# Looking up the eighth of nine small tables by matmul, not by gather, for the first pair of tiles

## The edit

Table 7 leaves the list `EXTRA`. Pair 0 looks it up, as the eighth of its lookups, and gathers table 8 alone; the table is loaded behind the first seven, before the ids of the other tiles, and is split as the seventh, ahead of table 0.

```diff
-EXTRA = [7, 8]
+EXTRA = [8]
 FIRST = [("look", 0), ("look", 1), ("turn", 0), ("look", 2), ("turn", 1), ("look", 3), ("turn", 2), ("look", 4),
-         ("turn", 3), ("look", 5), ("turn", 4), ("look", 6), ("extra", 0)]
+         ("turn", 3), ("look", 5), ("turn", 4), ("look", 6), ("look", 7), ("extra", 0)]
...
@@ ScalarE
             split_table(6)
             move_look(0, 6, True)
+            split_table(7)
+            move_look(0, 7, True)
             move_extra(0)
             place(0, True)
-            fill(0, 1, SECOND[0:6], True, True)
-            split_table(7)
-            fill(0, 1, SECOND[6:10], True, True)
+            fill(0, 1, SECOND[0:10], True, True)
             split_table(8)
             fill(0, 1, SECOND[10:], True, True)
             move_extra(1)
...
@@ VectorE
             mark(0, 6, True)
             split_table(5)
+            mark(0, 7, True)
+            split_table(6)
             mark(1, 0, False)
-            split_table(6)
-            for k in range(1, 7):
+            split_table(7)
+            for k in range(1, 8):
                 mark(1, k, False)
-            split_table(7)
-            mark(1, 7, False)
             split_table(8)
             mark(1, 8, False)
```

## What the kernel has to compute

```python
# B = 2048 samples, 26 tables of 1000 to 125000 rows of 128 floats
e = jnp.stack([tbl_0[ids[:, 0]], tbl_1[ids[:, 1]], ..., tbl_25[ids[:, 25]]], axis=1)
sd = jnp.einsum('bfd,bd->bf', e, dense)
ss = jnp.einsum('bfd,bgd->bfg', e, e)
iu, ju = jnp.triu_indices(26, k=1)
z = jnp.concatenate([dense, sd, ss[:, iu, ju]], axis=1)
h = jnp.concatenate([z, dense], axis=1)
h = jnp.maximum(h @ W_top1 + b_top1, 0.0)
h = jnp.maximum(h @ W_top2 + b_top2, 0.0)
y = h @ W_top3
```

## Baseline

| | |
|---|---|
| time, median of 3 runs | 374.69 us (373.35 to 375.02) |
| the profiled execution: time, span | 372.48 us, 370.7 us |
| TensorE busy | 342.7 us (92%) |
| GpSimd busy | 263.6 us (71%) |
| VectorE busy | 229.9 us (62%) |
| ScalarE busy | 153.4 us (41%) |
| chain that ended last | TensorE 82%, VectorE 11%, issue 5% |

### One profiled run, no edit

One profiled execution on the slowest core, in us unless ns is written; L12 is line 12 of the kernel. 1 busy time (PEld: TensorE's weight loads), 2 busy tenths in 40 slices (PEclk: granted clock), 3 DMA queues, 4 the chain that ended last, 5 costly groups with the idle time before them and its releaser, 6 DMA issues.

```text
span 370.7 us, 14819 instructions
## 1 busy us (share of the span) xinstructions
PE 342.7 (92%) x6458; PEld 319.8 (86%) x6458; DVE 229.9 (62%) x133; ACT 153.4 (41%) x393; POOL 263.6 (71%) x286
## 2 busy tenths in 40 slices
PE   1877997899999999999999999999999999999986
PEld 1766897789998899989998899988999889988885
DVE  5696999197934699076870968527892569503330
ACT  1688272236323453155422454233532444324713
POOL 6777777777777777777777777777777777777500
PEclk9999999999999999999999999999999999999999
DMA  6993478222322323223232222222222222222100
GB/s 172 268 218 86 121 201 248 53 80 73 73 74 61 78 65 77 65 57 77 74 74 58 68 74 71 78 57 72 68 73 64 57 56 57 54 52 53 52 5 0
DMA packets 23718, 31.17 MB, mean 84 GB/s; under 512 B 6722, under 2 KB 17746, under 8 KB 23692
## 3 DMA queue, kind: packets, MB, share of 16 engines
q0 software_dynamic: 8896, 18.24, 19.3%
q1 hardware_dynamic: 14764, 12.55, 13.1%
q10 hardware_dynamic: 32, 0.01, 0.0%
HBM read 30.77 MB, written 0.01 MB: 83 GB/s over the span
## 4 chain that ended last, share of the span: by engine, by line
PE 82%; DVE 11%; issue 5%; DMA 1%; ACT 1%; SPq 0%; DVEq 0%
PE psT L673 33%; PE psG L735 13%; PE psM L768 12%; PE psT L697 8%; PE psM L781 8%; DVE hot L570 8%; PE psM L759 3%; PE psM L789 2%; DVE low L585 2%; PE psM L748 1%; DMA ids_here<-picks 1%; PE psT L768 1%; DVE gram L596 0%; ACT high L385 0%; ACT psM L384 0%
## 5 line engine op out<-in xcount | busy, mean ns | idle before, releaser
L348 POOL DMA_INDIRECT rows<-tbl,idx x272 | 257.0, 945 | 83.6 <-issue 80.8
L570 DVE TENSOR_TENSOR hot<-ids_here,psR 125x2048 fp32r<-125x2048 int16 (+1 forms) x69 | 166.6, 2445 | 13.3 <-PE psT L673 8.7
L596 DVE STREAM_TRANSPOSE gram<-psG 128x864 f32<-128x864 f32 (+1 forms) x32 | 43.3, 1434 | 112.1 <-PE psG L735 112.0
L673 PE MATMUL psT<-hot,high 125*128 125x256 f32 x586 | 85.5, 289 | 7.8 <-DVE low L585 5.9
L673 PEld LDWEIGHTS psT<-hot,high 125*128 125x128 f32 x586 | 74.4, 189 | 11.1 <-issue 5.1
L673 PE MATMUL psT<-hot,low 125*128 125x256 f32 x586 | 81.4, 282 | 0.0
L673 PEld LDWEIGHTS psT<-hot,low 125*128 125x128 f32 x586 | 74.9, 188 | 0.0
L418 ACT COPY emb<-psT 128x128 f32<-128x128 f32 x69 | 28.0, 406 | 95.2 <-PE psT L673 86.5
L735 PE MATMUL psG<-emb 128*27 128x27 f32 x4096 | 53.6, 193 | 6.5 <-issue 2.2
L735 PEld LDWEIGHTS psG<-emb 128*27 128x27 f32 x4096 | 44.2, 104 | 16.4 <-issue 10.6
L428 ACT COPY emb<-psT 128x512 f32<-128x512 f32 (+1 forms) x80 | 43.5, 556 | 17.0 <-PE psT L697 17.0
(11 more groups left out here) (41 smaller groups left out, 132.6 us busy)
## 6 DMA issues: line engine op xcount, KB each, us to landing
ids_here<-picks SPq DMA_DIRECT2D x69, 64.0 KB
rows<-tbl,idx POOLq DMA_INDIRECT x272, 2.6
raw<-tbl SPq DMA_DIRECT2D x6, 448.0 KB
raw<-tbl SPq DMA_DIRECT2D x3, 560.0 KB
rows<-dense SPq DMA_DIRECT2D x16, 64.0 KB
w1p<-w_pairs SPq DMA_DIRECT2D x1, 702.0 KB
gram<-w_dense SPq DMA_DIRECT2D x1, 512.0 KB, 8.2
w2s<-w SPq DMA_DIRECT2D x1, 512.0 KB, 6.0
```

The costliest lines, as they stand in the source:

```text
L348: pool.indirect_dma_start(out=rows[q][:, s, :], out_offset=None, in_=tables[f], in_offset=bass.IndirectOffsetOnAxis(ap=idx[:, tile, f:f + ...
L570: nc.vector.tensor_tensor(hot[k % HOTS][:, 0:ch, :], ids_here[k][0:KR, :].unsqueeze(1).broadcast_to([KR, ch, 2 * P]), psR[0:KR, row_at[ch] ...
L596: nc.vector.transpose(dst, src).then_inc(gram_turned, 1)
L673: last = nc.tensor.matmul(bank[:, 0:2, :], part, one, start=(m == 0), stop=(m == len(parts) - 1))
```

## A guess before measuring

Bound by a VectorE chain (masks, low halves of tables) where the change acts, by TensorE after about 65 us. 374.7 + 4.2 - 0.2 = 378.7 us; predicted 378.6 us, range 375.3 to 380.8 us.

## On the chip

The kernel now needs 2.0% more time.

The changed kernel takes 381.45 us (median of four) against 374.04 us before. One of the four, 388.60 us at a mean clock of 0.969, is a slow run that the ratio leaves out; the others are 381.00, 381.16 and 381.73 us. The ratio is 1.0196, 95% interval 1.0161 to 1.0230, or 7.3 us more. The forecast was 378.6 us, with a range up to 380.8 us.

A forecast was written before the change was run, and what follows sets the result against it.

The forecast's parts named there:

- Mask, split and eighth lookup put the first products 4.2 us later: Ahead of the first products: mask (about 2.7 us), split (0.34 + 1.14 us) and lookup (2.6 us) move their start from 35.72 to 39.9 us.
- The sum: Whole kernel: 374.7 us before, plus 4.2 us for later first products, less 0.2 us, gives 378.7 us.
- Little of that comes back before the end: Behind the first products: TensorE stood idle perhaps 3 us before the first features, yet little of the 4.2 us returns.
- the term of the forecast: First products: their later start was to add 4.2 us to the kernel's time.
- Two gathers fewer save tenths at most: GpSimd and TensorE: two gathers (2.5 us in all) and two transposes of 0.1 us removed save at most some tenths.
- The earlier 0.6 MB delays the ids of the later tiles by 2 us and costs TensorE nothing: Loads at the start: second ids come about 2 us later, costing the gathers what they gained and TensorE nothing.
- The strongest way to the other side, that the gathers set the end: Kernel's end: gathers, not TensorE, set it, so two fewer give 372.2 us; faster by over 0.5% had chance 0.12.

## Afterwards

### Why the prediction was right in direction and too small

The change costs 7.3 us (ratio 1.0196, interval 1.0161 to 1.0230), and two causes of about equal size make it up. One was forecast: the first pair's products start later. The other was not: the change adds 18 matmuls to TensorE's instruction stream. The stream has fixed places at which TensorE may have to wait until its next instructions are loaded, and these now fall on other work, into and behind runs of small products, where the wait is longer. The kernel before with nothing but 18 small matmuls added, in time in which TensorE was idle anyway, took 377.60 us, 1.10% more (4.1 us; 2.5 to 5.7). The changed kernel with 110 such matmuls added, which with its own 18 makes 128, just the distance between two such places, took 377.80 us, 1.11% more than before (4.1 us; 3.3 to 5.0). The two parts add up to 8.2 us against 7.3 us measured, within their intervals; each holds what the clock lost behind it. In the profiled pair, which is 9.2 us apart, the late start is 4.3 us, the stalls are 2.4 us more (0.94 + 0.94 us before; 1.75 + 0.88 + 1.68 us after), and the two groups at half clock lost 2.8 us.

- **Mask, split and eighth lookup put the first products 4.2 us later: right.** They were forecast for 39.9 us and start at 40.06 us, against 35.72 us; the lookup, forecast for 36.2 us, starts at 36.34 us. The durations of the rows before could simply be added up, since VectorE had no idle time left in this stretch. (The sum set out from 374.7 us, the median of three runs; from the 374.04 us of four it gives 378.0 us.)
- **Little of that comes back before the end: right up to the first features, not settled behind them.** The ninth lookup of the second pair started 3.6 us later, so 0.8 us had come back; the first features came 4.7 us later, as that lookup then ran at half clock. Holding the first products of the kernel before back by 3.1 us, without the change, cost 0.78% (2.9 us; 1.8 to 4.1), but about 1.2 us in its three runs at a mean clock of 1.000 (374.6 us on average; 373.3 us for the runs of the kernel before at 0.999 or more). The changed kernel with the 110 matmuls cost 4.1 us, near the term of the forecast; that this is the late start alone is not shown, as this kernel has the early load too.
- **Two gathers fewer save tenths at most: nothing of it is seen.** No run took the gathers out alone, and GpSimd did not end earlier: it started its last gather at 351.07 us, against 348.79 us before, since it waited for ids. Before, the last transpose of rows came 2.5 us behind the start of the last gather, so the gathers had little lead left; after, it comes 7.9 us behind it, so they had enough.
- **The earlier 0.6 MB delays the ids of the later tiles by 2 us and costs TensorE nothing: too small, and true only beside the late start.** GpSimd waited 5.02 us for these ids in the changed kernel. Loading the table early in the kernel before, and nothing else, cost 0.46% (1.7 us; 0.6 to 2.9): there GpSimd waited 2.46 us, and over 300 us later TensorE waited 1.28 and 0.35 us for rows, since the gathers had no lead. The changed kernel's trace has no such wait. TensorE's wait for rows of tile 0, at about 28 us, was 1.57 to 3.30 us in seven traces with the early load and 0.19, 1.52 and 1.75 us in three without, so it is not shown to come from the load.
- **The sum had no term for what lies behind the first products: this is the step that failed.** It took TensorE's later work as unchanged, and so had nothing for the waits for instructions: the 18 matmuls alone cost the kernel before 4.1 us (2.5 to 5.7). From the first products to the end the profiled kernels take 333.3 to 337.8 us when the stream is moved by nothing or by 128 (five kernels) and 339.0 to 340.9 us when it is moved by 18 or 32 (five kernels), whichever of them has the change. The places sit 128 matmuls apart where the stretch between them has no waits. Before, one fell behind the 11th matmul of the first layer (0.11 us of idle time), the next behind the 115th product of the second half (0.94 us), and one near the end (0.94 us) with 0.10 us at the next place. After, they fall 18 matmuls earlier in the work: behind the 121st product (1.75 us), and near the end at 0.88 and 1.68 us.
- **The strongest way to the other side, that the gathers set the end: did not happen.** With two fewer the time rose.

What makes the stalls can be seen in the traces, by the times of the packets of the queue that brings instructions (19 packets of 16 KB in each kernel, 20 in the three with 110 or more matmuls added). A matmul has a weight load of its own, so 128 matmuls are 256 instructions. The ten traces have 25 stalls of this kind of 0.88 to 2.00 us (those that moved with the instructions; the idle time ahead of the ninth lookup, which moved with the split of its table, is another). All 25 end 1.28 to 1.58 us after such a packet has landed. Counted in TensorE's own instructions, waits included and to within one instruction, those of the first 100 us lie at one and the same place of every 256, and so do those near the end, behind the loop. The Trainium skill, Runtime: NRT & Kernel Launch, section Instruction fetch mechanics, says that an engine's instructions are refilled in blocks of 16 KiB, which are 256 instructions; both numbers agree. The same section calls a boundary "mostly hidden"; here the measurement differs, with 0.9 to 2.0 us for the costly ones, and it decides.

The middle of the run is the contrast. TensorE's program runs pairs 1 to 6 in a loop, and from 126 to 336 us, in its later passes, no such packet moves in any trace; nor does a stall of this kind stand there. The same matmul of the loop shows it: with 14 matmuls put into the changed kernel it waits 1.04 us at 92.75 us, in the first pass, and in none of the five later passes, with the same 126 products in the 128 matmuls ahead of it. With 18 matmuls added to the kernel before, another waits 1.00 us in the first pass, at 88.80 us, and in none of the later ones. So the shift of 18 acts only ahead of the loop, in its first pass and behind it.

The length follows from the time between two boundaries. Near the end of five traces two stalls follow each other, 3.45 to 4.01 us apart: the next packet starts 1.04 to 1.61 us after TensorE has passed a boundary, takes 0.88 to 1.34 us, and TensorE goes on 1.29 to 1.57 us later. Where TensorE gets through a block of 256 instructions sooner than that, it waits for the rest: 128 products take 1.3 to 2.0 us, while 128 matmuls of lookups or layers, at 0.12 us each, take 15 us. Why a packet starts sooner or later (it was 0.75 us after the boundary in the kernel with its products held back, where the stall in the middle was absent) stays open.

The clock adds to it. In the changed kernel's profile TensorE stood idle for 2.13 us ahead of the ninth lookup, the granted clock fell to 0.62 and 0.53 in the next stretches, and the lookup took 4.1 us and not 2.6 us; behind the 1.75 us stall it fell again, and the first layer took 4.27 us and not 2.94 us. Yet work put into the first gap kept the clock up there and the kernel took 384.66 us, its stream being shifted by 14 more; and with 110 matmuls added at the start the same gap of 2.12 us was followed by a full clock. How much of the 7.3 us the clock carries was not isolated. In the profiled execution the two slow groups come to about 2.8 us (4.12 less 2.63, and 4.27 less 2.94), and all three runs of the changed kernel that count had a mean clock of 0.991. The times go with the clock in other kernels too: with 18 matmuls added, two runs at 0.999 took 376.54 and 376.80 us, two at 0.991 and 0.995 took 378.83 and 378.39 us; the kernel before, beside the experiments, took 373.3 us on average in 13 runs at 0.999 or more and 374.1 us in six at 0.991 or less. So the shift costs about 3 us with the clock full, and the rest of its 4.1 us goes with a lower clock; that the clock is the cause of the rest is not shown.

### What to carry to other kernels

Adding instructions to a program moves every later one, and here that counted in its straight parts, ahead of the loop and behind it, and not in the later passes of the loop. Where a trace shows idle time in the middle of a dense run of small matmuls, released by nothing, compare its place in instructions with the kernel before; if it moved by just what was added, a few small matmuls in idle time tell the cost of the place from that of the change. Here the place cost as much as the change itself, so a variant judged without this would have been misjudged by half. And a load put earlier delays what stands behind it in its queue: the ids came late, GpSimd waited, and the bill came at the other end of the kernel, where the gathers had no lead left.

### What the runs showed of the hardware that was not expected

- Stalls of TensorE at fixed places, 128 matmuls (256 instructions) apart: adding 14 matmuls moved one from behind the 121st product to behind the 107th, adding 110 moved that near the end from the 3rd to the 21st product. Costly ones took 0.9 to 2.0 us and ended 1.28 to 1.58 us after a packet of 16 KB had landed from the queue that brings instructions.
- From 126 to 336 us, in the later passes of TensorE's loop of 814 matmuls, no such packet moved and no such stall stood, in any of the ten traces.
- Eighteen matmuls that run in idle time made the kernel 1.1% slower (0.7 to 1.5).
- Idle time of 2.1 us ahead of the same lookup was followed by about half the granted clock in three profiled kernels (0.50 to 0.55 in the slowest stretch of 2 us), and by a full clock in another.
